# Recency factors of six heads in eight and the averages' initial values by GpSimd, with the weights split in other rows

**Trace summary.** One profiled execution on the slowest core, in us unless ns is written; L12 is line 12 of the kernel. 1 busy time (PEld: TensorE's weight loads), 2 busy tenths in 40 slices (PEclk: granted clock), 3 DMA queues, 4 the chain that ended last, 5 costly groups with the idle time before them and its releaser, 6 DMA issues.

```text
span 993.1 us, 28225 instructions
## 1 busy us (share of the span) xinstructions
PE 956.1 (96%) x9216; PEld 770.4 (78%) x9216; DVE 835.4 (84%) x1758; ACT 742.5 (75%) x1838; POOL 456.8 (46%) x838
## 2 busy tenths in 40 slices
PE   3799999999999999999999999999999999999997
PEld 2577777777777777777777776788888888888886
DVE  5789888889888888988888885698889888888886
ACT  2378887888888888888888776867777777777774
POOL 4357767677677686776786554229300000000000
PEclk9999999999999999999999999999999999999999
DMA  2322322322322323323223220111111111111111
GB/s 55 95 63 75 93 73 76 98 72 75 92 76 75 93 79 82 84 78 93 77 78 84 72 59 20 43 44 46 51 43 53 43 46 50 47 50 47 50 46 40
DMA packets 115002, 64.95 MB, mean 65 GB/s; under 512 B 74637, under 2 KB 113813, under 8 KB 114865
## 3 DMA queue, kind: packets, MB, share of 16 engines
q1 hardware_dynamic: 114145, 62.94, 23.5%
q10 hardware_dynamic: 720, 0.20, 0.1%
HBM read 15.36 MB, written 16.38 MB: 32 GB/s over the span
## 4 chain that ended last, share of the span: by engine, by line
PE 79%; DVE 11%; POOL 3%; issue 3%; ACT 2%; DMA 1%; SPq 1%; DVEq 0%; POOLq 0%; ACTq 0%
PE ps_o L1344 10%; PE ps_st L1319 10%; PE ps_s L1292 9%; PE ps_st L1536 8%; PE ps_qk L1552 8%; PE ps_s L1536 8%; PE ps_in L1552 8%; DVE mx L921 6%; PE ps_tail L1563 2%; PE ps_st L1327 2%; PE ps_tail L1378 2%; PE ps_tail L1357 2%; PE ps_tail L1244 2%; PE ps_qk L1257 1%; DVE x_left L819 1%
## 5 line engine op out<-in xcount | busy, mean ns | idle before, releaser
L921 DVE TENSOR_REDUCE mx<-ps_s 125x2 f32<-125x500 f32 x512 | 338.5, 670 | 66.0 <-PE ps_s L1292 64.0
L705 ACT ACTIVATE pt<-ps_st 125x500 f32<-125x500 f32 x512 | 305.0, 596 | 89.8 <-PE ps_st L1327 80.9
L1292 PE MATMUL ps_s<-stacks 96*125 96x250 bf16 x1024 | 200.0, 278 | 5.8 <-DVE mx L921 4.5
L1319 PE MATMUL ps_st<-stacks 100*125 100x250 bf16 x1024 | 204.5, 281 | 1.1 <-ACT pt L705 1.1
L600 POOL TENSOR_TENSOR pt<-pt,factor 125x250 f32<-125x250 f32 x256 | 168.2, 672 | 31.0 <-ACT pt L705 31.0
L1138 DVE TENSOR_TENSOR stacks<-stacks 128x1000 bf16<-128x1000 f32 x128 | 154.0, 1203 | 4.4
L1292 PEld LDWEIGHTS ps_s<-stacks 96*125 96x125 bf16 x1024 | 124.1, 140 | 21.2 <-issue 11.7
L1319 PEld LDWEIGHTS ps_st<-stacks 100*125 100x125 bf16 x1024 | 114.4, 137 | 33.5 <-ACT pt L705 21.4
L1344 PE MATMUL ps_o<-pt,v_sb 125*17 125x250 f32 x2048 | 134.0, 379 | 0.0
L775 ACT ACTIVATE stacks<-ps_st,b_sel 128x250 f32<-128x250 f32 x256 | 99.1, 471 | 38.5 <-PE ps_st L1536 38.5
L1136 DVE CAST stacks<-stacks 128x1000 bf16<-128x1000 f32 x128 | 86.9, 679 | 43.3 <-PE ps_qk L1552 25.0
(11 more groups left out here) (211 smaller groups left out, 1552.9 us busy)
## 6 DMA issues: line engine op xcount, KB each, us to landing
stacks<-parts SPq DMA_DIRECT2D x384, 62.5 KB, 2.5
h_rows<-h_all SPq DMA_DIRECT2D x64, 125.0 KB
stacks<-h_rows SPq DMA_DIRECT2D x64, 125.0 KB
out_h<-stacks SPq DMA_DIRECT2D x64, 125.0 KB
wf<-in_w SPq DMA_DIRECT2D x16, 256.0 KB, 3.6
xq_rows<-xq SPq DMA_DIRECT2D x48, 62.5 KB
xe_rows<-xe SPq DMA_DIRECT2D x48, 62.5 KB, 2.5
x_raw<-in_x SPq DMA_DIRECT2D x16, 125.0 KB, 3.2
```

What stands on the lines that cost most here:

```text
L705: act.activation(pt[0:P, h, :, :].rearrange("p a t -> p (a t)"), ps_st[h % 2][0:P, 0:NT * T], ACT.Exp, scale=LAMBDA).then_inc(s_exp, 1)
L921: dve.tensor_reduce(mx[0:P, row.u % 2, h * NT:(h + 1) * NT], ps_s[h % 2][0:P, 0:NT * T].rearrange("p (a t) -> p a t", a=NT), AX_X, ALU.max ...
L1292: last = pe.matmul(ps_s[h % 2][0:P, t * T:(t + 1) * T], head(0, row, h, ROWS_MAX, t * P, P), head(1, row, h, ROWS_MAX, 0, T), start=True, ...
L1319: last = pe.matmul(ps_st[h % 2][0:P, t * T:(t + 1) * T], head(1, row, h, ROWS_ALL, t * P, P), head(0, row, h, ROWS_ALL, 0, T), start=(t == ...
```

**Starting point.**

- median of 3 runs: 994.06 us (993.13 to 995.02)
- profiled execution, its own time: 994.86 us
- span of the profile: 993.1 us
- attention rows: to about 600 us; value products of successive rows start at 302.01 and 311.14 us
- TensorE, VectorE, ScalarE, GpSimd busy in 330 to 420 us: 89.78, 79.07, 74.85, 62.87 us
- GpSimd busy, whole span: 456.8 us
- granted TensorE clock: 0.999 of full speed

**Computes.**

```python
# tokens: differences along time, embedding, average in both directions
x_diff = concat([0, xt[:, 1:] - xt[:, :-1]])           # (64, 250, 32)
x_emb = x_diff @ W_ve.T + b_ve
c[0] = x_emb[0]; c[t] = 0.1 * x_emb[t] + 0.9 * c[t-1]  # ewma, forward and backward
h = (ewma(x_emb) + flip(ewma(flip(x_emb)))) / 2 @ W_lin.T + b_lin
# attention: 8 heads of 16, with a recency term for keys behind the query
bias = where(k <= q, (k - q) * log(0.9), 0)
attn = softmax(q @ k.T / 4 + bias)
h = h + (attn @ v) @ w_out.T + b_out                   # q, k, v from layernorm(h)
# experts: 2 of 8 per row, gelu(gelu(x @ w1 + b1) @ w2 + b2), weighted
h = h + experts(layernorm(h))
```

**Change tried.** Three things. The six heads 0, 1, 2, 4, 5 and 6 get their factor from GpSimd, and only heads 3 and 7 the product with `diag`; head 0's factor stands ahead of the next row's `max_parts`. The initial values of the two averages (`starts`, and their two copies) are made by GpSimd and no longer by VectorE. The weights of an expert are split in rows 0, 1, 4 and 5 of eight, after head 7, where it was rows 1 to 4 after head 5; `deviation_of_inputs` stands at head 2.

```diff
-BY_POOL = 2
+SPLIT_ROWS = (0, 1, 4, 5)
+BY_POOL = (0, 1, 2, 4, 5, 6)
...
                 pool.tensor_tensor(x_diff[:, 1:T], x_raw[:, 1:T], x_raw[:, 0:T - 1], ALU.subtract).then_inc(s_diff, 1)
 
+                pool.wait_ge(s_diff, group + 1)
+                pool.tensor_scalar(starts[:], x_diff[:, 0:T:T - 1], 1.0 / ALPHA, None, ALU.mult).then_inc(s_ends, 1)
+                pool.wait_ge(s_ends, group * 3 + 1)
+                pool.tensor_tensor(x_left[:, 0:1], starts[:, 0:1], zero[:], ALU.add).then_inc(s_ends, 1)
+
             def both_averages(group):
                 pool.wait_ge(s_scan, group * 2 + 2)
+                pool.tensor_tensor(x_diff[:, T - 1:T], starts[:, 1:2], zero[:], ALU.add).then_inc(s_ends, 1)
                 pool.wait_ge(s_ends, group * 3 + 3)
...
                 for h in range(NH):
+                    if i.exists and h in BY_POOL:
+                        near(i, h)
                     if h == 0 and nxt.exists:
                         max_parts(nxt)
-                    if i.exists and h % HG < BY_POOL:
-                        near(i, h)
                     if h == 1 and done.exists:
                         deviation(done)
-                    if h == 1 and begins_group(ahead) and ahead.group > 0:
+                    if h == 2 and begins_group(ahead) and ahead.group > 0:
                         deviation_of_inputs(ahead.group)
...
-                    if h == 5 and i.exists and 1 <= i.u <= 4:
-                        split_piece(i.first // L, i.u - 1)
+                    if h == 7 and i.exists and i.u in SPLIT_ROWS:
+                        split_piece(i.first // L, SPLIT_ROWS.index(i.u))
...
-            def ends(group):
-                dve.wait_ge(s_diff, group + 1)
-                if group > 0:
-                    dve.wait_ge(s_smooth, group * 2)
-                dve.tensor_scalar(starts[:], x_diff[:, 0:T:T - 1], 1.0 / ALPHA, None, ALU.mult).then_inc(s_ends, 1)
-
             def average_forward(group):
...
-                dve.tensor_copy(x_left[:, 0:1], starts[:, 0:1]).then_inc(s_ends, 1)
...
-                dve.tensor_copy(x_diff[:, T - 1:T], starts[:, 1:2]).then_inc(s_ends, 1)
...
-            ends(0)
             average_forward(0)
...
-                if h % HG < BY_POOL:
+                if h in BY_POOL:
                     last.then_inc(s_st, 1)
                     return
...
-                pe.wait_ge(s_near, row.count(2 * BY_POOL, BY_POOL * (g + 1)))
+                pe.wait_ge(s_near, row.count(len(BY_POOL), sum(h < HG * (g + 1) for h in BY_POOL)))
```

More of the change, by code:

```diff
@@ L982, in iteration @@
                     if h == (3 if i.index == -3 else 5) and begins_averages(i):
-                        ends(begins_averages(i))
                         average_forward(begins_averages(i))
```

**Estimate beforehand.** The prediction took TensorE to set the pace in the attention rows of the first 600 us. From 994 us it took 14 us (TensorE) and 4 us (VectorE) and added 11 us (GpSimd): 987 us, range 976 to 1002.

**After the run.** The kernel now needs 0.55% more time.

| | before | after |
|---|---|---|
| median | 993.67 us (993.13 to 995.02, 4 runs) | 999.51 us (999.44 to 999.81, 4 runs) |
| ratio | | 1.0055, 95% interval 1.0041 to 1.0069 |
| span of the profile | 993.1 us | 997.8 us |
| TensorE, VectorE, ScalarE, GpSimd busy in 330 to 420 us | 89.78, 79.07, 74.85, 62.87 us | 87.45, 78.11, 74.59, 78.20 us |

The account below looks back on a forecast made before the run.

Parts of the forecast that it names:

- GpSimd gives back 0.7 us in each group, 11 us: GpSimd's uneven rows: over 9 us of work in two rows per group, costing 0.7 us in each of 16 groups, 11 us.
- GpSimd's load: GpSimd's busy time per row in the attention rows: from 6.5 to 8.0 us, 8.4 us with gaps between dependent operations.
- The value products wait for the third head's factor, in the two busiest rows of a group: In a group's two rows with splits and differences or averages, that factor comes up to 1 us late for the value products.
- TensorE saves 128 slots of 0.11 us, 14 us: Two distance-term matmuls leave each attention row, 128 in all, each a slot of 0.11 us: 14 us off TensorE.
- the 274 ns of the row: Profile mean of the distance-term matmul, called misleading; it would give 35 us off TensorE.
- VectorE saves 12 us of its time, of which 4 count: VectorE loses 0.75 us in each of 16 groups, 12 us; it mostly waits for scores, so a third counts, 4 us.
- place the first head's factor: GpSimd's slack ahead of the maxima's parts, mostly 1.8 us per row: the first head's factor now fits into it.
- The other side, GpSimd slowest in every row, 9.3 us a row, 1005 us: Attention rows: GpSimd's 8.4 us plus 0.9 us waits for exponentials make 9.3 us rows, kernel 1005 us; slower had chance 0.28.
- the 9.13 us that the forecast started from: Time of an attention row before the change, with TensorE setting the pace.

**Why the prediction was wrong.**

The main cause of the slowdown: GpSimd takes its work strictly in turn, and with two more multiplications in each row the two results that TensorE needs soonest came too late. With the recency correction of heads 2 and 6 left out on any engine the changed kernel took 980.9 us; with it on GpSimd 999.5 us. The 18.6 us between are 7.7 us for the sum of the averages behind head 6's factor (with the sum ahead of it: 991.8 us) and 10.5 us for head 2's factor (left out as well: 981.3 us). Each of these differences is uncertain by one or two us. Little is left for the load as such: head 6's factor loads GpSimd as much as head 2's, and with the sum ahead of it cost 0.4 us.

Point by point: the forecast was 987 us, faster, as what TensorE and VectorE save (14 and 4 us) with 11 us given back by GpSimd. The time lay in its range, but on the other side of the time before.

- **GpSimd gives back 0.7 us in each group, 11 us.** This is the step that failed. It measured 18.6 us, 1.2 us in each group. What was missed is the second consumer. The forecast counted the sum of the averages only as work in a busy row, and did not ask who waits for it. In the order of the changed kernel it stood behind head 6's factor, which itself waited 1.24 us for an exponential, and TensorE's next product started 0.06 us behind the sum. In the trace of before TensorE started it 0.05 us behind the sum in every second group: a result without slack already, and the place where a later sum had to show. GpSimd's load was forecast well, 8.0 us of a row for 7.9 (78.2 of 90 us, at 9.07 us a row).
- **The value products wait for the third head's factor, in the two busiest rows of a group.** The consumer is right and 10.5 us are close to the 11 us, but that is in part luck: they started 0.10 us behind that factor in every row. The factor was late not by the splits and averages of busy rows but by its own place: four small operations, 1.6 us in all, stood between it and the second head's factor in each row, and it started 1.3 us or more behind its exponential. The value products began 1.0 to 1.3 us behind the fourth head's exponential, and 0.98 us before the change.
- **TensorE saves 128 slots of 0.11 us, 14 us.** The slot was read rightly, and that it is not the 274 ns of the row: 0.22 us between the two products of neighbours without it, 0.33 us with it. The Trainium skill, page "TensorE: Matmul & The Clock Gate", section "Back-to-back issue gap", has a formula for an isolated matmul, and for 250 columns at the full clock it gives 250 / 2.4 + 2.5 = 107 ns as an estimate; the trace agrees with 0.11 us. But the 128 products were worth only 7.5 us (988.4 us with them on TensorE, 980.9 us without). This term was 6.6 us too large, and so missed the time nearly as much as GpSimd's did. In the profiled executions they were worth 10.8 us, and there 2.2 us appear as longer waits of the scores for the transfers that fill the stacks (2.4 us for 0.2); the rest is open.
- **VectorE saves 12 us of its time, of which 4 count.** Moving the initial values alone brought 1.3 us (993.3 us, ratio 0.9987, 0.9977 to 0.9996). In every second group it shortened the first row from 9.12 to 8.64 us; in the others that row was 8.64 us already, and the second row grew from 9.66 to 9.92 us, where TensorE's product starts 0.05 us behind the sum of the averages.
- **The order and the rows of the split were given no term of the sum.** Together they were worth 4.9 us (988.4 us for 993.3 us), and the traces show the sum of the averages no longer behind a split; with six factors in the order of before the kernel took 1038.8 us. The forecast used the new order only to place the first head's factor, which was right: GpSimd's idle time ahead of the maxima's parts fell from 101.8 to 0.7 us.
- **The other side, GpSimd slowest in every row, 9.3 us a row, 1005 us.** GpSimd was not slowest in every row: from 330 to 420 us it was busy 78.2 of 90 us and even waited for exponentials. A row took 9.07 us, and 9.00 us before; the 9.13 us that the forecast started from was a single row. GpSimd was late at two places, not too slow as a whole.

The terms as measured are differences between successive kernels: 994.7 - 1.3 - 4.9 - 7.5 + 18.6 = 999.6 us. They add up by construction, so this is a ledger of the steps and no check of them.

**What to carry to other kernels.**

When work moves to an engine with slack, the sum of its busy time is the smaller question. List each result that the limiting engine takes from it, read in the trace how far each lies ahead of its consumer (1.6 to 3.2 us for the factors of the first four heads here, 0.05 us for the sum of the averages), and look at what now stands in front of it in the queue, above all an operation that itself waits for a third engine. Put the result that is needed soonest first: nearly the same work on GpSimd in three orders took 1038.8, 999.5 and 991.8 us. And what a shorter limiting engine gains can be less than its slots sum to: here 14 us of slots were worth 7.5 us, and waits for transfers that had been hidden began to show.

**What the hardware showed that was not expected.**

The scans of VectorE took longer beside GpSimd's multiplications, though nothing in them was changed. The forward scan in the groups of VectorE, 60 to 580 us, of the kernel before and of the changed one:

```profile
L819 DVE TENSOR_TENSOR_SCAN x_left<-keep,starts,x_diff 128x249 f32<-128x249 f32 x13 | 11.7, 901 | 0.5
```

```profile
L822 DVE TENSOR_TENSOR_SCAN x_left<-keep,starts,x_diff 128x249 f32<-128x249 f32 x13 | 14.9, 1148 | 0.0
```

Before, single scans took 0.73 us or 1.04 us in turn, the latter where a weight split ran beside it (303.94 us in the trace). Now each takes 1.15 us, with factors beside it from its start to its end:

```profile
305.20 2.31 POOL L609 TENSOR_TENSOR pt<-pt,factor 125x250 f32<-125x250 f32 x3
305.26 1.15 DVE L822 TENSOR_TENSOR_SCAN x_left<-keep,starts,x_diff 128x249 f32<-128x249 f32 x1
```

The Trainium skill, page "SBUF — State Buffer", section "Who interferes with whom", says that an instruction of VectorE with two SBUF inputs contends with one of GpSimd that reads SBUF; both do here. The trace agrees that they slow each other: the scan was drawn out from 0.73 to 1.15 us, and the factor that began during it from 0.67 to 1.04 us. For the forward scan this is 0.25 us in each group on VectorE, which takes back a third of the 0.75 us that left it. The same page of the Trainium skill, section "SBUF: two separate sides", calls the loser fully blocked, and the traces agree. In the eight kernels 211 scans began while a GpSimd instruction was under way. Where that one had 0.26, 0.34, 0.51 or 0.62 us still to run, the scan took 0.05, 0.14, 0.31 or 0.41 us more than its 0.73 us: each time all of what was left but 0.20 us.

The granted clock of TensorE was 0.50, the level of 1.2 GHz, from 20 to 50 us in the profiled execution after the change. From 20 to 40 us TensorE was busy 10.17 us of 20; in the kernel before it was busy 10.21 us there, at a granted clock of 1.00. An execution with a granted clock of 1.000 over the span took 999.81 us, the profiled one with 0.982 took 999.54 us: it cost nothing here.
